# Two softmax attentions: score operands stored once, clears on ScalarE, the division spread over three tiles, and value products ahead of the second key-major score

**Trace summary.** How to read it: one execution, slowest core, us unless ns; L and a number is a source line. 1 busy time by engine, 2 the same in 40 slices (tenths; PEclk the granted TensorE clock), 3 DMA queues, 4 the chain that set the end, 5 groups by cost and what they waited for, 6 DMA issues and landing times.

```text
span 2743.4 us, 62971 instructions
## 1 busy us (share of the span) xinstructions
PE 2112.5 (77%) x20059; PEld 1193.6 (44%) x20122; DVE 1858.5 (68%) x3795; ACT 1309.6 (48%) x2717; POOL 507.1 (18%) x941
## 2 busy tenths in 40 slices
PE   4449858788888686649999964558999999999746
PEld 2336544477777352324444433313333333333434
DVE  4856655555555558448888855368999999998371
ACT  4311105433333120317777753237777777777322
POOL 4312330134444200201111111001111111111003
PEclk9655557799999879659999986669999999999676
DMA  2332210000000000231111100521111111111001
GB/s 65 75 101 65 83 38 0 7 0 0 0 0 0 9 0 8 89 116 36 34 30 35 35 4 3 138 76 36 35 35 35 35 35 35 35 35 29 19 0 31
DMA packets 146724, 99.03 MB, mean 36 GB/s; under 512 B 61150, under 2 KB 126055, under 8 KB 146602
## 3 DMA queue, kind: packets, MB, share of 16 engines
q1 hardware_dynamic: 146602, 97.37, 13.3%
HBM read 56.88 MB, written 39.85 MB: 35 GB/s over the span
## 4 chain that ended last, share of the span: by engine, by line
PE 46%; DVE 30%; issue 9%; SPq 5%; ACT 5%; POOL 2%; DMA 2%; DVEq 1%; POOLq 0%; ACTq 0%; another core or an unknown queue 0%; PEldq 0%
DVE ba_blockmax L2285 10%; PE psum L2049 8%; PE psum L2071 8%; PE psum L2060 6%; SPq L1986 4%; DVE X L1281 2%; PE psum L405 1%; PE psum L645 1%; DVE dn_arena L925 1%; ACT tt_sg L1634 1%; DVE tt_aT L1689 1%; PE psum L634 1%; PE psum L668 1%; PE psum L1596 1%; PE psum L1605 1%
## 5 line engine op out<-in xcount | busy, mean ns | idle before, releaser
L2285 DVE TENSOR_REDUCE ba_blockmax<-psum 128x16 f32<-128x1024 f32 x512 | 599.6, 1221 | 49.5 <-PE psum L2049 22.9
L2151 ACT ACTIVATE ba_pt<-psum 128x512 f32<-128x512 f32 x1024 | 551.5, 599 | 134.3 <-PE psum L2060 120.0
L2049 PE MATMUL psum<-ba_ks,ba_qs 64*128 64x512 bf16 x1024 | 343.6, 416 | 105.1 <-DVE ba_blockmax L2285 66.0
L2287 DVE TENSOR_REDUCE sa_negmax<-psum 128x1 f32<-128x1024 f32 x256 | 301.7, 1220 | 84.7 <-PE psum L2049 84.0
L2151 ACT ACTIVATE sa_pt<-psum 128x512 f32<-128x512 f32 x512 | 268.1, 601 | 121.1 <-DMA dn_pst<-dn_arena 64.3
L2060 PE MATMUL psum<-ba_qs,ba_ks 64*128 64x512 bf16 x1024 | 314.9, 380 | 1.2 <-DMA ba_qs<-ba_mparts 0.8
L2071 PE MATMUL psum<-ba_pt,ba_vh 128*32 128x256 f32 x4096 | 314.6, 390 | 0.1
L2049 PEld LDWEIGHTS psum<-ba_ks,ba_qs 64*128 64x128 bf16 x1024 | 115.3, 148 | 296.5 <-issue 293.8
L2049 PE MATMUL psum<-sa_ks,sa_qs 96*128 96x512 bf16 x512 | 205.8, 407 | 37.5 <-DMA sa_ks<-sa_kstk 30.4
L2060 PE MATMUL psum<-sa_qs,sa_ks 128*128 128x512 bf16 x449 | 170.0, 382 | 1.8 <-ACT sa_pt L2151 1.6
L2071 PEld LDWEIGHTS psum<-ba_pt,ba_vh 128*32 128x32 f32 x4096 | 92.3, 108 | 147.3 <-issue 139.4
(11 more groups left out here) (479 smaller groups left out, 3997.5 us busy)
## 6 DMA issues: line engine op xcount, KB each, us to landing
ba_qs<-ba_qstk SPq DMA_DIRECT2D x128, 96.0 KB, 2.1
ba_ks<-ba_kstk SPq DMA_DIRECT2D x128, 96.0 KB, 2.2
sa_qstk<-sa_pq SPq DMA_DIRECT2D x48, 128.0 KB
sa_kstk<-sa_pk SPq DMA_DIRECT2D x48, 128.0 KB
sa_qs<-sa_qstk SPq DMA_DIRECT2D x32, 192.0 KB, 2.6
sa_ks<-sa_kstk SPq DMA_DIRECT2D x32, 192.0 KB, 2.7
ba_qstk<-ba_pq SPq DMA_DIRECT2D x48, 128.0 KB, 2.3
ba_kstk<-ba_pk SPq DMA_DIRECT2D x48, 128.0 KB, 2.3
```

The lines of the kernel that those rows point to most:

```text
L2049: last = nc.tensor.matmul(bank(2 * slot + h), qs[b][0:KP, :].rearrange("p (a r) -> p r a", r=NTB)[:, r, :], ks[b][0:KP, h * HALF:(h + 1) * ...
L2151: nc.scalar.activation(pt[x_][:, :, h * P:(h + 1) * P].rearrange("p j (a m) -> p j a m", m=2), bank(4 + slot).rearrange("p (a j m) -> p j ...
L2285: ins = nc.vector.tensor_reduce(blockmax[g][:, r, :], src.rearrange("p (n s) -> p n s", s=BLOCK), AXX, ALU.max, negate=True)
L2287: ins = nc.vector.tensor_reduce(negmax[g][:, r:r + 1], src, AXX, ALU.max, negate=True)
```

**Timings so far.**

- time, median of 3 runs: 2738.13 us (2733.06 to 2747.27)
- time of the profiled execution: 2745.53 us
- span of the profiled execution: 2743.4 us
- busy PE / DVE / ACT / POOL: 2112.5 / 1858.5 / 1309.6 / 507.1 us
- share of the chain that ended last: PE / DVE / issue / SPq / ACT: 46 / 30 / 9 / 5 / 5 %
- sa: stores of the parts issued: 1128.7 to 1199.1 us
- ba: stores of the parts issued: 1729.8 to 1794.6 us
- ba: key-major scores of the 64 heads: 1822.4 to 2549.9 us

**Reference program.**

```python
# sa: plain softmax attention; the 8 value matrices are summed over heads by the final reshape
xn = (x - mu) * rsqrt(var + 1e-5) * gamma + beta
q, k, v = xn @ Wq + bq, xn @ Wk + bk, xn @ Wv + bv      # split by head
p = softmax(einsum('bhsd,bhtd->bhst', q, k) / sqrt(16))
x = x + rearranged(einsum('bhst,bhtd->bhsd', p, v))

# ba: blocks of 64 keys, running maximum m, and a denominator of its own form
scores = einsum('bhqd,bhkd->bhqk', Q, K_blk) / sqrt(8)
m_new = maximum(m, scores.max(-1))
corr = exp(m - m_new)
exp_scores = exp(scores - m_new)
chunk_sum = exp_scores.sum(-1)
l_new = chunk_sum * corr + chunk_sum
out_new = out * corr + einsum('bhqk,bhkd->bhqd', exp_scores, V_blk)
# after the last block: x = x + (out / l) @ out_w.T + out_b
```

**Patch.**

- The HBM buffers hold each part once: 6 stores a half instead of 12. The loads put the repeated rows in place: for each operand three DMAs, of 3, 1 and 2 parts (q) and 2, 3 and 1 parts (k), each from part 0 on, instead of one DMA. sa issues 6 loads a head instead of 2, ba 12 instead of 4. In ba the rows 0 to 63 are loaded three heads ahead and the rows 64 to 127 two heads ahead, under two sets of semaphores.
- The clears of the operand buffers move from GpSimd to ScalarE, ahead of the layer norm's ScalarE work (an activation that reads a constant with stride 0). The sum of sa's value weights moves on VectorE between the statistics and the normalising of the layer norm.
- The projections use PSUM banks 2 to 7 instead of 0 to 5, and each waits only for its own 512 columns of the normalised input. sa's value bias is spread over 128 rows once and added by VectorE, instead of four matmuls of one row a half.
- ba: `negmax` and `prev` come from two independent reductions instead of a reduction and a dependent minimum. ba: denominator, reciprocal and product stand behind the row maxima of tiles 5, 6 and 7 instead of together behind tile 5. In sa the reciprocal stays at tile 5, and the product stands behind tile 6.
- ba only: the value products stand between the second query-major and the second key-major score of a tile instead of behind both.

```diff
...
-    order = {"q": (0, 0, 0, 1, 1, 2), "k": (0, 1, 2, 0, 1, 0)}
+    windows = {"q": (3, 1, 2), "k": (2, 3, 1)}
...
-    stk = {n: nc.dram_tensor(f"{tag}_{n}stk", (N, KR, S), BF16, kind="Internal").ap() for n in "qk"}
+    stk = {n: nc.dram_tensor(f"{tag}_{n}stk", (N, 3 * HD, S), BF16, kind="Internal").ap() for n in "qk"}
...
+    def clear(a):
+        c_ = Chain(a, a_own)
+
+        def fill(tile, value):
+            c_.do(nc.scalar.activation(tile, k.mhalf[0:tile.shape[0], 0:1].to_broadcast(list(tile.shape)), ACT.Identity, scale=-2.0 * value))
+
+        for g in range(3):
+            fill(qs[g][:, :], 0.0)
+            fill(ks[g][:, :], 1.0)
+            fill(vh[g][:, :, :].rearrange("p n e -> p (n e)"), 0.0)
+        fill(vall[:, :, :, :].rearrange("p n t e -> p (n t) e")[:, :, HD], 0.0 if blocked else 1.0)
+        c_.sync()
+        if blocked:
+            fill(vall[P - BLOCK:P, :, NTB - 1, HD], 1.0)
+        c_.restart()
+        a.sem_inc(ready, 1)
+
+    def weights(v):
+        c_ = Chain(v, own)
+        v.wait_ge(w_in, 16 * n_w)
+        if not blocked:
+            c_.do(nc.vector.tensor_reduce(w["v"][:, :], wv_full[:, :, :], AXX, ALU.add))
+            c_.do(nc.vector.tensor_reduce(bv_row[:, :], bv_full[:, :, :], AXX, ALU.add))
+        c_.do(nc.vector.memset(den[:, :], 0.0))
+        c_.restart()
+        v.sem_inc(ready, 1)
...
-        xt = layer_norm(k, tag)
-        n_w = 4
+        xt = layer_norm(k, tag, first_scalar=clear, second_vector=weights)
...
+        xt = layer_norm(k, tag, twice=True, affine=(gamma_beta[:, 0:1], gamma_beta[:, 1:2]), affine_in=(aff_in, 16),
+                        first_scalar=clear, second_vector=weights)
...
+    def heads(eng, body, fewer=0):
         for c in range(first_heads):
             body(Head(0, c), c)
-        with eng.Fori(0, rounds) as i:
+        with eng.Fori(0, rounds - fewer) as i:
             for c in range(first_heads, first_heads + 3):
                 body(Head(i, c), None)
-        for c in range(N - last_heads, N):
+        for c in range(N - last_heads - 3 * fewer, N):
             body(Head(0, c), c)
...
                 for n in "qk":
-                    for blk, part in enumerate(order[n]):
-                        dst = stk[n][bass.ds(i * H, H), blk * HD:(blk + 1) * HD, g * GT:(g + 1) * GT]
+                    for part in range(3):
+                        dst = stk[n][bass.ds(i * H, H), part * HD:(part + 1) * HD, g * GT:(g + 1) * GT]
                         s.dma_start(dst, parts[n][g][:, part, :]).then_inc(stored[g], 16)
         for g in range(2):
-            s.wait_ge(stored[g], B * 12 * 16 + 1)
+            s.wait_ge(stored[g], B * 6 * 16 + 1)
         s.wait_ge(ready, 2)
 
-        def load(n):
+        def load(n, at, landed):
             b = n.c % 3
             for t_, dst in (("q", qs), ("k", ks)):
-                src = stk[t_][bass.ds(n.of(1), 1), :, :].rearrange("n r s -> (n r) s")
-                for at in copies:
-                    s.dma_start(dst[b][at:at + KR, :], src).then_inc(loaded[b], 16)
+                row = at
+                for parts_ in windows[t_]:
+                    src = stk[t_][bass.ds(n.of(1), 1), 0:parts_ * HD, :].rearrange("n r s -> (n r) s")
+                    s.dma_start(dst[b][row:row + parts_ * HD, :], src).then_inc(landed[b], 16)
...
-                load(n.at(2))
+                load(n.at(2), K0, key_loaded if blocked else loaded)
+            if blocked and (c is None or c < N - 3):
+                for z in range(2):
+                    s.wait_ge(rows_in[z], n.of(4, 4))
+                k.plain(s)
+                load(n.at(3), 0, loaded)
             if c is None or c < N - 1:
                 maxima(n.at(1))
 
-        load(Head(0, 0))
-        load(Head(0, 1))
+        load(Head(0, 0), 0, loaded)
+        load(Head(0, 1), 0, loaded)
+        if blocked:
+            load(Head(0, 2), 0, loaded)
+            load(Head(0, 0), K0, key_loaded)
+            load(Head(0, 1), K0, key_loaded)
         maxima(Head(0, 0))
-        heads(s, body)
...
     def tensor(t):
         t.wait_ge(ready, 2)
-        for g in range(2):
-            t.wait_ge(xt[g], NG // 2 + 1)
+        if not blocked:
+            nc.tensor.matmul(bank(7)[:, 0:P], k.ones_row[:, :], bv_row[:, :], start=True, stop=True).then_inc(bias_out, 1)
         for i in range(B):
             for g in range(2):
+                t.wait_ge(xt[g], i + 2)
                 t.wait_ge(rest_in[g], i + 1)
                 t.wait_ge(v_in[g], i + 1)
+                if not blocked and i == 0 and g == 1:
+                    t.wait_ge(bias_in, 1)
                 cols = k.XT[:, i * S + g * GT:i * S + (g + 1) * GT]
                 for z, n in enumerate("qk"):
-                    nc.tensor.matmul(bank(3 * g + z), w[n][:, :], cols, start=True, stop=True)
-                if not blocked:
-                    for m in range(GROUP):
-                        nc.tensor.matmul(bank(3 * g + 2)[:, m * P:(m + 1) * P], k.ones_row[:, :], bv_row[:, :], start=m == 0, stop=False,
-                                         skip_group_check=True)
+                    nc.tensor.matmul(bank(2 + 3 * g + z), w[n][:, :], cols, start=True, stop=True)
                 for m in range(GROUP):
-                    last = nc.tensor.matmul(bank(3 * g + 2)[:, m * P:(m + 1) * P], k.XT[:, i * S + g * GT + m * P:i * S + g * GT + (m + 1) * P], w["v"][:, :],
-                                            start=blocked and m == 0, stop=True, skip_group_check=True)
+                    last = nc.tensor.matmul(bank(4 + 3 * g)[:, m * P:(m + 1) * P], k.XT[:, i * S + g * GT + m * P:i * S + g * GT + (m + 1) * P], w["v"][:, :],
+                                            start=m == 0, stop=True, skip_group_check=True)
                 last.then_inc(projected[g], 1)
...
+        def value_sums(n, c, x_):
+            if x_ == 5 and c != 0:
+                t.wait_ge(out_read, n.of(1))
+            values(n, x_)
+            if c != 0:
+                values(n.at(-1), x_ + NTB)
+
         def body(n, c):
             for x_ in range(NTB):
                 lead = n.at((x_ + LEAD) // NTB)
                 r = (x_ + LEAD) % NTB
                 ahead = c is None or lead.c < N
                 if ahead and r == 0:
-                    t.wait_ge(loaded[lead.c % 3], lead.third(32 * len(copies), 32 * len(copies)))
+                    t.wait_ge(loaded[lead.c % 3], lead.third(96, 96))
                 if x_ == 0:
                     t.wait_ge(m_in[n.c % 3], n.third(48, 49))
+                    if blocked:
+                        t.wait_ge(key_loaded[n.c % 3], n.third(96, 96))
                 for h in range(2):
                     if ahead:
                         rows_scores(lead, r, h)
+                    if h == 1 and blocked:
+                        value_sums(n, c, x_)
                     key_scores(n, x_, h)
-                if x_ == 5 and c != 0:
-                    t.wait_ge(out_read, n.of(1))
-                values(n, x_)
-                if c != 0:
-                    values(n.at(-1), x_ + NTB)
+                if not blocked:
+                    value_sums(n, c, x_)
                 if x_ == 4 and c != 0:
                     turn_out(n.at(-1), False)
...
-        for g in range(3):
-            c_.do(nc.gpsimd.memset(qs[g][:, :], 0.0))
-            c_.do(nc.gpsimd.memset(vh[g][:, :, :], 0.0))
-            c_.do(nc.gpsimd.memset(ks[g][:, :], 1.0))
-        c_.do(nc.gpsimd.memset(vall[:, :, :, HD], 0.0 if blocked else 1.0))
-        c_.sync()
-        if blocked:
-            c_.step(nc.gpsimd.memset(vall[P - BLOCK:P, :, NTB - 1, HD], 1.0))
-        c_.restart()
-        p.sem_inc(ready, 1)
+        p.wait_ge(ready, 2)
...
             if blocked:
                 if n.c >= 3:
                     p.wait_ge(corr_in, n.of(1, -2))
-                    k.plain(p)
+                p.wait_ge(prev_in, n.of(1, 1))
+                k.plain(p)
                 c_.step(nc.gpsimd.tensor_tensor(dcorr[g][:, :], negmax[g][:, :], prev[g][:, :], ALU.subtract))
                 p.sem_inc(dcorr_in, 1)
...
     def vector(v):
         c_ = Chain(v, own)
-        v.wait_ge(w_in, 16 * n_w)
         if not blocked:
-            c_.do(nc.vector.tensor_reduce(w["v"][:, :], wv_full[:, :, :], AXX, ALU.add))
-            c_.do(nc.vector.tensor_reduce(bv_row[:, :], bv_full[:, :, :], AXX, ALU.add))
-        c_.do(nc.vector.memset(den[:, :], 0.0))
-        c_.restart()
-        v.sem_inc(ready, 1)
+            v.wait_ge(bias_out, 1)
+            c_.step(nc.vector.tensor_copy(bv_all[:, :], bank(7)[:, 0:P]))
+            c_.restart()
+            v.sem_inc(bias_in, 1)
...
                 k.plain(v)
-                src = bank(3 * g + 2).rearrange("p (m h e) -> p h m e", m=GROUP, h=H)
+                src = bank(4 + 3 * g).rearrange("p (m h e) -> p h m e", m=GROUP, h=H)
                 dst = vall[:, bass.ds(i * H, H), g * GROUP:(g + 1) * GROUP, 0:HD]
```

(90 more changed lines are left out.)

6 lines of the change are left out of this document (1 added, 5 removed).

**Predicted.** Store issue on SyncE bounds the store stretches, PE sa's heads, DVE ba's heads with PE and ACT close behind. Gains 34 + 27 + 6 - 3 + 19 = 83 us take 2738 to 2655 us, range 2612 to 2700 us.

**Effect.** Faster: a run takes 2.8% less time than it did.

The changed kernel takes 2664.64 us (median of 4 runs, 2658.34 to 2667.09), the kernel before 2742.7 us in the runs beside it (4 runs, 2733.06 to 2748.69). The ratio is 0.9715 with a 95% interval of 0.9678 to 0.9752, so the kernel is faster by 2.5 to 3.2%. The forecast was 2655 us, with a range of 2612 to 2700 us.

What follows compares the result with a forecast made beforehand.

Steps and rivals of the forecast that it cites:

- The stores: Store stretches of sa and ba: with issue halved, ScalarE and VectorE alternation limits at 5.6 us a half; 34 and 27 us less.
- The starts: Starts of sa and ba: value-weight sums and GpSimd clears leave the path, projections start before the whole norm ends; 6 us less.
- The longer string of loads: Ahead of the first head: more loads in a row take back about 3 us.
- the first three steps: Store stretches 34 + 27 us less, starts of both stages 6 us less, loads ahead of the first head 3 us back.
- sa's heads: Heads of sa: PE is busy for 346 of 350 us, so the smaller division changes nothing.
- ba's heads: Heads of ba: DVE leads and waits on its own results; 0.3 us a head saved, 19 us in all.
- The value order: Heads of ba: value products may part 512 paired score matmuls, 156 us, two thirds on the path; 2778 us, 0.03 slower.

**Why the forecast held.**

The main cause of the gain is the halved number of stores. With that part alone in the old kernel, the stretches from the first store to the first operand load fell from 78.2 to 51.7 us in sa and from 71.1 to 46.3 us in ba, 51.3 us together, and in the whole change by 52.3 us. Two smaller causes add to it: ba's heads gave 21.6 us, and the two stretches from the norm to the first store gave 12.7 us. sa's heads took back 6.1 us. With 0.4 us between ba's first load and its first key-major score that makes 80.9 of the 82.3 us between the two profiles; the rest lies in code that the change does not touch.

The chain that ended last, in sa's stores before (1128 to 1207 us):

```profile
by line: SPq L1986 80.9%; issue 13.2%; DMA sa_kstk<-sa_pk 4.4%; DVE sa_pk L2270 0.8%; SPq L1979 0.5%; SPq L1996 0.4%; SPq L105 0.2%; DVEq L59 0.1%; SPq L1989 0.0%
```

The issuing of the stores held 80.9% of this stretch (79.5% in ba) and their landing 4.4%. In the changed kernel, over 52 us, these are 25.9% and 19.8%, and VectorE and ScalarE hold most of the rest. That speaks for the number of issues as the limit before. The bytes written were halved with it, and no run separates the two.

**The stores.** Said: 61 us off, 34 in sa and 27 in ba, because the issue on SyncE's queue no longer sets the pace and a half of 512 tokens then takes 5.6 us, the alternation of ScalarE and VectorE. Measured: 26.5 and 25.8 us. ScalarE's first copy of q starts 8 times from 1686.5 to 1726.0 us in ba, 5.64 us apart, so the pace of ba was met. sa is off, and this is the step that was mis-sized: there the same copy comes every 6.37 us (1112.1 to 1156.7). The forecast left out that ScalarE may write a buffer only once the stores of the half before last have landed. In the trace of the changed kernel this is what ended its idle time, in sa (first) and in ba:

```profile
  DVEq L2317: 15.1, 8
  ACT sa_pk L2187: 11.6, 8
  DMA sa_kstk<-sa_pk: 11.1, 3
...
  DVEq L2317: 14.5, 8
  ACT ba_pk L2187: 11.6, 8
  DMA ba_kstk<-ba_pk: 8.0, 3
```

These lines say until what the engine sat idle before the instructions on the part buffers (us, times). The lines of the queue and of the other engine are the alternation; the DMA lines are waits for landed stores, 11.1 and 8.0 us. So ba's 5.64 us holds 8.0 us of such waits too, 1 us a half: the forecast of 5.6 met the number with a term missing, which is luck and not the mechanism as forecast. The landing waits differ by only 3.1 us between the two, the stretches by 6.4. In sa the stores also leave more slowly, one lasting 620 ns against 551 ns in ba; how the rest of the difference divides stays open.

**The starts.** Said: 6 us for both. Measured: 6.0 in sa and 6.7 in ba. The step counted what left the path in sa and rated the rest too low: the clears on ScalarE run while VectorE does the statistics, and in ba these clears had held GpSimd until 1718.4 us, right up to the first projection at 1718.6, which by the profile waited 1.46 us for GpSimd.

A part that the forecast did not have is TensorE's clock. From the first projection to ScalarE's first copy of its result, in ba before and in the changed kernel (the granted clock is the third number from the right):

```profile
1718.50:1724.20 5.70, 5.62 (x13) 3.55 (x14) 0.00 (x0) 0.00 (x0) 0.00 (x0) 0.50 0.00 0
```
```profile
1683.40:1686.50 3.10, 3.10 (x15) 1.97 (x15) 0.00 (x0) 0.83 (x2) 0.00 (x0) 1.00 0.00 0
```

The first projections took 5.7 us at half of full clock (1.2 GHz) before, and 3.1 us at full clock (2.4 GHz) after: 2.6 of ba's 6.7 us. Ahead of them TensorE had transposed the 32 tiles of the norm in six groups with pauses between (1707.50 to 1717.12 us), and now does so in one run of 6.96 us (from 1676.65). In sa the same stretch fell from 5.9 us at 0.74 of full clock to 3.1 us at full clock, with the bias matmuls gone as well. The stores have no part in the starts: with the parts stored once alone, the two stretches took 39.8 and 31.3 us, against 39.3 and 32.0 before. How much the clears, the weight sums, the banks and the earlier projections each brought was not run apart.

The longer string of loads, for which 3 us were taken back, cost 1.0 us ahead of sa's first score and nothing in ba, where the first key-major score even came 0.4 us sooner after the first load. The errors of the first three steps, 61 for 52.3, 6 for 12.7 and -3 for about -0.6, cancel almost entirely: 64 said, 64.4 measured.

**sa's heads.** Said: no change, since PE is busy for 346 of 350 us. Measured: 6.1 us slower, 4.2 of them by the placement of the division's product (1.0 is the longer string of loads above; 0.9 stays open). The mistake was to take it that a step of VectorE, which has slack here, can be placed anywhere. In the changed kernel, one head of sa (start us, us, engine; only some lines):

```profile
1371.77 0.28 DVE L2371 TENSOR_TENSOR sa_onorm<-sa_oS,sa_recip 128x128 f32<-128x128 f32 x1
...
1372.31 3.58 DVE L2338 TENSOR_REDUCE sa_negmax<-psum 128x1 f32<-128x1024 f32 x3 [0.26 <-DVE sa_onorm L2371]
...
1373.33 0.38 PE L2109 MATMUL psum<-sa_qs,sa_ks 128*128 128x512 bf16 x1
1373.68 0.41 PE L2098 MATMUL psum<-sa_ks,sa_qs 96*128 96x512 bf16 x1
```

The product stands between two row maxima and pushes the second to 1372.31. The three maxima of that row take 3.58 us, about 1.2 each, so the first ends at about 1373.5, and TensorE's next query-major score, due 0.22 us after the one before it as its neighbours are, comes 0.35 us after it, at 1373.68. That is 0.13 us in this head, and would be 4.2 us over 32 heads. Behind tile 5 the product runs while VectorE is waiting for scores anyway, as in the kernel before, where it ran from 1403.71 to 1404.00 us and VectorE then still waited 0.33 us for TensorE's score. With the product put back there, sa's stretch fell by those 4.2 us.

**ba's heads.** Said: 19 us, 0.3 us a head, since VectorE leads and waits for its own results. Measured: 21.6 us, 0.34 us a head, and with the division and the minima put back in one run the gain was gone (730.9 us). VectorE in one head of the kernel before, then of the changed kernel:

```profile
1998.20 3.51 DVE L2285 TENSOR_REDUCE ba_blockmax<-psum 128x16 f32<-128x1024 f32 x3
2001.86 0.28 DVE L2298 TENSOR_REDUCE ba_prev<-ba_blockmax 128x8 f32<-128x120 f32 x1
2002.34 0.17 DVE L2300 TENSOR_TENSOR ba_negmax<-ba_prev,ba_blockmax 128x8 f32<-128x8 f32 x1 [0.21 <-DVE ba_prev L2298]
2002.59 2.46 DVE L2285 TENSOR_REDUCE ba_blockmax<-psum 128x16 f32<-128x1024 f32 x2
2004.97 0.16 DVE L2309 SCALAR_TENSOR_TENSOR ba_den<-ba_corr,ba_oS 128x8 f32<-128x8 f32 x1
2005.16 0.20 DVE L2310 RECIPROCAL ba_recip<-ba_den 128x8 f32<-128x8 f32 x1
2005.51 0.22 DVE L2318 TENSOR_TENSOR XT<-ba_oS,ba_recip 128x64 f32 x1
2006.06 1.23 DVE L2285 TENSOR_REDUCE ba_blockmax<-psum 128x16 f32<-128x1024 f32 x1 [0.33 <-DVE XT L2318]
```
```profile
1903.70 3.48 DVE L2336 TENSOR_REDUCE ba_blockmax<-psum 128x16 f32<-128x1024 f32 x3
1907.31 0.29 DVE L2349 TENSOR_REDUCE ba_negmax<-ba_blockmax 128x8 f32<-128x128 f32 x1
1907.51 0.27 DVE L2350 TENSOR_REDUCE ba_prev<-ba_blockmax 128x8 f32<-128x120 f32 x1
1907.69 1.21 DVE L2336 TENSOR_REDUCE ba_blockmax<-psum 128x16 f32<-128x1024 f32 x1
1909.43 1.22 DVE L2336 TENSOR_REDUCE ba_blockmax<-psum 128x16 f32<-128x1024 f32 x1 [0.53 <-PE psum L2098]
1910.58 0.16 DVE L2358 SCALAR_TENSOR_TENSOR ba_den<-ba_corr,ba_oS 128x8 f32<-128x8 f32 x1
1910.65 1.22 DVE L2336 TENSOR_REDUCE ba_blockmax<-psum 128x16 f32<-128x1024 f32 x1
1911.79 0.20 DVE L2365 RECIPROCAL ba_recip<-ba_den 128x8 f32<-128x8 f32 x1
1911.90 1.18 DVE L2336 TENSOR_REDUCE ba_blockmax<-psum 128x16 f32<-128x1024 f32 x1
1912.99 0.22 DVE L2371 TENSOR_TENSOR XT<-ba_oS,ba_recip 128x64 f32 x1
1913.84 2.36 DVE L2336 TENSOR_REDUCE ba_blockmax<-psum 128x16 f32<-128x1024 f32 x2 [0.63 <-DVE XT L2371]
```

Before, the row maxima stop for 0.88 us (2001.71 to 2002.59) and 1.01 us (2005.05 to 2006.06), 1.89 us a head. After, they stop for 0.51 us at the two minima (1907.18 to 1907.69), for nothing around the denominator, for 0.03 us around the reciprocal, and for 0.76 us at the product: about 1.3 us, 0.6 less. So the product still stops them: over most of ba's heads, the waits for it are 25.3 us against 20.2 before (1776 to 2440 us against 1825 to 2530). In this one head some 0.37 us of the saving lies at the minima and 0.22 at the division; how much each brings in time was not run apart. Only 0.34 of the 0.6 us reached the head. The rest shows up as waits for TensorE: DVE's idle time until PE's query-major scores rose from 22.9 to 41.1 us over the heads, and TensorE's idle time until DVE's row maxima fell from 66.0 to 17.6 us. The lead has passed to TensorE.

**The value order.** The strongest way to a slower kernel was that value products between the scores part two matmuls that run side by side on the two halves of the array, at up to 104 us. Measured: 3.8 us in ba's heads (702.3 us with the value products behind both scores, 706.1 ahead of the second). Most of the pairs are not lost but formed anew. In the changed kernel, behind the value products:

```profile
1906.71 0.39 PE L2109 MATMUL psum<-ba_qs,ba_ks 64*128 64x512 bf16 x1
1906.71 0.44 PE L2098 MATMUL psum<-ba_ks,ba_qs 64*128 64x512 bf16 x1
1906.94 0.38 PE L2109 MATMUL psum<-ba_qs,ba_ks 64*128 64x512 bf16 x1
1906.99 0.38 PE L2098 MATMUL psum<-ba_ks,ba_qs 64*128 64x512 bf16 x1
```

The second key-major score (L2109) now starts together with the first query-major score (L2098) of the next tile, wherever that one need not wait for VectorE. The Trainium skill, TensorE: Matmul & The Clock Gate, section Part 3: Packing small matmuls — row/col tiling, says that matmuls on separate parts of the array run concurrently; by these four lines, each pair starting within 0.05 us, the trace agrees.

That is not all of it. ba's key-major scores in the changed kernel, then with the value products behind both scores (busy us, mean ns), there with TensorE's wait on this operand (us, times):

```profile
L2109 PE MATMUL psum<-ba_qs,ba_ks 64*128 64x512 bf16 x1024 | 338.3, 382 | 0.8 <-DMA ba_qs<-ba_mparts 0.5
```
```profile
L2109 PE MATMUL psum<-ba_qs,ba_ks 64*128 64x512 bf16 x1024 | 313.8, 380 | 2.0 <-DMA ba_qs<-ba_mparts 1.6
...
  DMA ba_qs<-ba_mparts: 21.1, 55
```

The new order keeps TensorE busy with key-major scores for 24.5 us more (338.3 against 313.8), so some pairs are lost. With the products behind both scores TensorE instead waited 55 times, 21.1 us in all, for the landing of the maxima that return as rows of the key-major operand; in the changed kernel 2 times, 2.8 us. That the cost of the order is only 3.8 us fits these two nearly cancelling; no run took the wait away by itself.

The forecast of 83 us is also near the 78.1 us between the medians because of such cancelling, not because each term was right.

**What to carry to other kernels.**

Where a queue that issues DMAs is on the chain, count the issues as well as the bytes: 12 stores a half became 6, with half the bytes, and 52 us left a kernel of 2740. The loads that make up for it are not free: issued as one string of 12 a head they went with 8.8 us more in ba's heads, and 2.1 us more with the loads split and half of them asked for a head earlier. Then look for what holds the buffers next; here it was the landing of those stores. Small dependent steps of a busy VectorE are best put one behind each of several long instructions, but on an engine with slack such a step belongs where the engine waits anyway: one tile later it cost sa's 32 heads 4 us.

**What the runs showed of the hardware.**

**Short VectorE instructions that wait for nothing nearly vanish beside long ones (in ba's heads of the changed kernel, the denominator and the reciprocal; the product does not).** The denominator starts at 1910.58 us while the maximum ahead of it is recorded until 1910.65, and the next maximum starts at 1910.65 while the denominator is recorded until 1910.74. In the kernel before, with a wait on each result, the same three steps stood in a row, starting at 2004.97, 2005.16 and 2005.51 us, and the next maximum 0.33 us behind the last one's end. The Trainium skill, VectorE: DVE Perf Modes, section The DRAIN you can't avoid, reports that in a row of eight copies a wait after each cost nothing extra, and adds that an instruction that is not held starts earlier. The trace agrees with the second: without a wait the starts lie 0.07 and 0.09 us ahead of the recorded end of the instruction before. Whether a wait alone costs something was not measured here: the version with ba's division in one run and the dependent minimum took 24.8 us more over 64 heads, and in it the place of the steps, their dependence and their waits changed together.

**TensorE's granted clock in the same closing code differs from profile to profile, and the time with it by more than some parts of this change are worth.** From the last key-major score of ba to the end, in three profiles (windows; TensorE's clock is the third number from the right): the changed kernel, the one with the value products put back, the one with ba's division put back.

```profile
2465.00:2661.00 196.00, 121.31 (x521) 86.88 (x513) 82.96 (x192) 47.92 (x65) 36.70 (x43) 0.68 0.06 17
```
```profile
2455.00:2638.00 183.00, 107.90 (x529) 78.72 (x521) 83.13 (x192) 48.06 (x66) 36.68 (x43) 0.74 0.07 18
```
```profile
2495.00:2694.00 199.00, 123.81 (x521) 88.64 (x513) 83.08 (x192) 47.95 (x65) 36.68 (x43) 0.65 0.06 17
```

DVE, ACT and POOL are busy for the same 83, 48 and 37 us, and PE for 107.9 to 123.8 us as the share of full clock falls from 0.74 to 0.65: the stretch takes 183 to 199 us. The whole times of single runs spread by up to 25 us for one kernel (with the value products put back, 2639.7 us at a mean granted clock of 0.864 and 2664.79 us at 0.852), and effects of 4 us had to be read from the stretch that an edit touches. What makes the grant differ between these runs stays open.
